# Post-norm attention and ternary feed-forward on one core: TensorE and ScalarE work on score tiles two at a time

**Profile.** How to read it: one execution, slowest core, us unless ns; L and a number is a source line. 1 busy time by engine, 2 the same in 40 slices (tenths; PEclk the granted TensorE clock), 3 DMA queues, 4 the chain that set the end, 5 groups by cost and what they waited for, 6 DMA issues and landing times.

```text
span 980.0 us, 17588 instructions
## 1 busy us (share of the span) xinstructions
PE 918.8 (94%) x5110; PEld 637.5 (65%) x5110; DVE 633.7 (65%) x1008; ACT 680.4 (69%) x1140; POOL 672.0 (69%) x503
## 2 busy tenths in 40 slices
PE   6799899999999999979989989999999999998985
PEld 3558666666666666658776866666666666666874
DVE  1665677777776677744457667777777777773455
ACT  3735988888878888851334598888878888875132
POOL 0007788988888989760341778889898988875034
PEclk9999999999999999999999999999999999999998
DMA  9834798888787887999000579888787787889201
GB/s 254 260 156 113 141 167 156 147 152 152 150 155 144 152 152 145 160 177 346 16 25 23 129 140 165 149 156 158 144 159 148 147 152 150 151 155 194 118 1 43
DMA packets 419814, 142.24 MB, mean 145 GB/s; under 512 B 405596, under 2 KB 413616, under 8 KB 418736
## 3 DMA queue, kind: packets, MB, share of 16 engines
q1 hardware_dynamic: 418160, 131.11, 67.8%
q10 hardware_dynamic: 1024, 8.39, 2.2%
q0 software_dynamic: 576, 2.10, 0.6%
HBM read 24.38 MB, written 8.13 MB: 33 GB/s over the span
## 4 chain that ended last, share of the span: by engine, by line
PE 56%; issue 15%; ACT 10%; DVE 9%; POOL 5%; DMA 2%; ACTq 1%; DVEq 1%; POOLq 0%
PE Sa L1054 14%; PE Sb L1054 12%; PE Oa L1083 9%; DVE nmax L774 5%; ACT P_parts L451 3%; POOL P_parts L385 3%; ACT probs_a L552 3%; PE Sb L1107 2%; PE Tb L1065 2%; PE Sa L1107 2%; DMA Wvo_lo<-wvo_low 2%; POOL g_lo L427 2%; PE Ta L1065 1%; PE Ob L1093 1%; ACT PT_hi L451 1%
## 5 line engine op out<-in xcount | busy, mean ns | idle before, releaser
L385 POOL TENSOR_TENSOR P_parts<-probs_a,P_parts 128x768 f16<-128x768 f32 x128 | 211.5, 1652 | 43.3 <-ACT P_parts L451 42.1
L385 POOL TENSOR_TENSOR P_parts<-probs_b,P_parts 128x768 f16<-128x768 f32 x128 | 211.6, 1655 | 36.8 <-ACT P_parts L451 36.6
L774 DVE TENSOR_REDUCE nmax<-Sb 128x1 f32<-128x1024 f32 x128 | 156.8, 1225 | 58.2 <-PE Sb L1054 58.2
L774 DVE TENSOR_REDUCE nmax<-Sa 128x1 f32<-128x1024 f32 x128 | 154.8, 1210 | 37.8 <-PE Sa L1054 37.7
L1083 PE MATMUL Oa<-PT_dma,V_hi 128*64 128x512 f16 x768 | 132.3, 385 | 0.0
L552 ACT ACTIVATE probs_b<-Sa,nmax 128x1024 f32<-128x1024 f32 x64 | 71.3, 1114 | 68.4 <-DVE nmax L777 68.2
L361 POOL TENSOR_TENSOR turned<-qmul 128x1024 f32<-128x1024 f32 x16 | 38.1, 2402 | 104.0 <-DVE qmul L769 104.0
L451 ACT ACTIVATE P_parts<-probs_a 128x768 f16<-128x768 f32 x128 | 107.8, 842 | 0.4 <-DMA PT_dma<-P_parts 0.4
L451 ACT ACTIVATE P_parts<-probs_b 128x768 f16<-128x768 f32 x128 | 107.3, 840 | 0.0
L1054 PE MATMUL Sa<-K_hi,Q_hi 128*128 128x512 f32 x256 | 93.1, 445 | 10.0 <-ACT probs_b L552 9.3
L1054 PE MATMUL Sb<-K_hi,Q_hi 128*128 128x512 f32 x256 | 93.5, 446 | 7.2 <-ACT probs_a L552 4.5
(11 more groups left out here) (293 smaller groups left out, 1946.0 us busy)
## 6 DMA issues: line engine op xcount, KB each, us to landing
QO<-turned SPq DMA_DIRECT2D x64, 128.0 KB, 2.4
TT<-ternary SPq DMA_DIRECT2D x2, 2304.0 KB, 10.8
PT_dma<-P_parts SPq DMA_TRANSPOSE x256, 3.7
ternary<-tern ACTq DMA_DIRECT2D x1, 2304.0 KB, 8.2
wo<-in_L_attn_w_o_dram SPq DMA_DIRECT2D x4, 512.0 KB, 8.5
xq<-in_L_attn_x_dram SPq DMA_DIRECT2D x2, 1024.0 KB, 10.0
wq_high<-Wq_hi ACTq DMA_DIRECT2D x1, 2048.0 KB, 12.8
Wvo_lo<-wvo_low ACTq DMA_DIRECT2D x2, 1024.0 KB, 8.4
```

What stands on the lines that cost most here:

```text
L385: nc.gpsimd.tensor_tensor(P_parts[:, n % DEEP, 1, :], probs[n % DEEP][:, KP * P:S], P_parts[:, n % DEEP, 0, :], ALU.subtract).then_inc(par ...
L774: nc.vector.tensor_reduce(nmax[:, n % 4:n % 4 + 1], SS[n % 2][:, :], AX.X, ALU.max, negate=True).then_inc(row_max, 1)
```

**Timings so far.**

| what | value |
|---|---|
| median of 3 runs | 987.49 us (984.86 to 988.55) |
| the profiled execution | 981.67 us, its span 980.0 us |
| TensorE (PE) busy | 918.8 us, 94% of the span |
| ScalarE (ACT) busy | 680.4 us, 69% |
| VectorE (DVE) busy | 633.7 us, 65% |
| GpSimd (POOL) busy | 672.0 us, 69% |
| chain of waits that ended last | PE 56%, issue 15%, ACT 10%, DVE 9%, POOL 5%, DMA 2% |
| nmax from a score bank, 128 x 1024 (line 774, DVE) | 1225 and 1210 ns each, 128 each |
| exponent of one tile, 128 x 1024 (line 552, ACT) | 1114 to 1121 ns |
| cast of one tile, 128 x 768 (line 451, ACT) | 840 and 842 ns, 128 each |

**Computes.**

```
c_kv = x @ w_dkv                         # latent of rank 64
c_q = x @ w_dq                           # latent of rank 192
k_r = rope(x @ w_kr)                     # 64, shared by the 16 heads
k = concat(k_r, c_kv @ w_uk)             # 64 + 128 for each head
q = concat(rope(c_q @ w_qr), c_q @ w_uq)
v = c_kv @ w_uv                          # 128 for each head
attn = softmax(q k^T / sqrt(192))
x = layernorm(x + (attn v) @ w_o)
h = silu(x @ w1q^T) * (x @ w3q^T)
x = layernorm(x + h @ w2q^T)
```

**Change tried.** TensorE's order for tiles n and n + 1 was: scores n + 2, transposes n, scores n + 3, transposes n + 1, two blocks of values. It becomes: scores n + 2, scores n + 3, transposes n, transposes n + 1, two blocks of values. ScalarE's order was: exponent n + 1, cast n, exponent n + 2, cast n + 1, eviction of the transposes (PT_hi). It becomes: exponent n + 2, eviction of the transposes, exponent n + 3, casts n + 2 and n + 3. The exponent of tile 1 and the casts of tiles 0 and 1 move ahead of a sequence's first pair, and the load of Wvo_lo at the end of the attention moves by one place. The row of sums (row_out) keeps its place behind the second pair of tiles of a group. VectorE, GpSimd and the DMA queue keep their programs.

```diff
--- before.py
+++ after.py
@@ -594,26 +594,36 @@
                 def pair_act(p, first, last):
                     pair = b * PAIRS + p
                     t0 = pair * TILES
-                    for n in range(TILES):
-                        if first and n == 0:
-                            act_.wait_ge(wq_out, 32)
-                            act_.wait_ge(rope_sum, b * 2 * GROUPS + 2 * GROUPS)
-                        if not (last and n == TILES - 1):
-                            exponent(t0 + n + 1, n + 1)
-                        else:
+                    for n in range(0, TILES, 2):
+                        ahead = not (last and n == TILES - 2)
+                        if last and n == TILES - 4:
+                            exponent(t0 + n + 2, n + 2)
+                            transposed_high(t0 + n + 1, n + 1)
                             act_.wait_ge(scores_ready, b * TILES * PAIRS + TILES * PAIRS)
                             act_.dma_start(Wvo_lo[:, :, :].rearrange("p j d -> p (j d)").bitcast(F),
                                            wvo_low).then_inc(wvo_in, 16)
-                        if first and n == 8:
-                            act_.wait_ge(lat_out, b * 8 * GROUPS + 8 * GROUPS)
-                            for j in range(2):
-                                act_.wait_ge(turned_out[j], b * 64 * GROUPS + 64 * GROUPS)
-                        part_high(t0 + n, n, None if first and n < DEEP else 16 * (t0 // DEEP + n // DEEP))
-                        if n % 2:
-                            transposed_high(t0 + n, n)
-                        if n in (3, 11) and not (first and n == 3):
+                            exponent(t0 + n + 3, n + 3)
+                        else:
+                            if ahead:
+                                exponent(t0 + n + 2, n + 2)
+                            if first and n == 8:
+                                act_.wait_ge(lat_out, b * 8 * GROUPS + 8 * GROUPS)
+                                for j in range(2):
+                                    act_.wait_ge(turned_out[j], b * 64 * GROUPS + 64 * GROUPS)
+                            transposed_high(t0 + n + 1, n + 1)
+                            if ahead:
+                                exponent(t0 + n + 3, n + 3)
+                        if ahead:
+                            for m in (n + 2, n + 3):
+                                part_high(t0 + m, m, None if first and m < DEEP else 16 * (t0 // DEEP + m // DEEP))
+                        if n % 8 == 2 and not (first and n == 2):
                             row_out(pair * 2 + (n // 8) - 1)
 
+                act_.wait_ge(wq_out, 32)
+                act_.wait_ge(rope_sum, b * 2 * GROUPS + 2 * GROUPS)
+                exponent(b * PAIRS * TILES + 1, 1)
+                for n in range(2):
+                    part_high(b * PAIRS * TILES + n, n, None)
                 pair_act(0, True, False)
                 with act_.Fori(1, PAIRS - 1) as p:
                     pair_act(p, False, False)
@@ -1139,18 +1149,20 @@
                 def pair_pe(p, first, last):
                     pair = b * PAIRS + p
                     t0 = pair * TILES
-                    for n in range(TILES):
-                        if not (last and n >= TILES - 2):
-                            scores(t0 + n + 2, (n + 2) % TILES, pair + (n + 2) // TILES)
-                        transpose_probs(t0 + n, pair * (TILES // 2) + n // 2, n, not (last and n >= TILES - 2))
+                    for n in range(0, TILES, 2):
+                        for i in range(2):
+                            if not (last and n == TILES - 2):
+                                scores(t0 + n + i + 2, (n + i + 2) % TILES, pair + (n + 2) // TILES)
+                        for i in range(2):
+                            transpose_probs(t0 + n + i, pair * (TILES // 2) + n // 2, n + i,
+                                            not (last and n == TILES - 2))
                         if first and n == 8:
                             pe.wait_ge(lat_out, b * 8 * GROUPS + 8 * GROUPS)
                         if not (first and n < 8):
                             if n % 8 == 2:
                                 sums_to_rows(pair * 2 + n // 8 - 1)
-                            if n % 2 == 1:
-                                for k in range(n % 8 - 1, n % 8 + 1):
-                                    values(pair * 2 + n // 8 - 1, 1 - n // 8, k)
+                            for k in range(n % 8, n % 8 + 2):
+                                values(pair * 2 + n // 8 - 1, 1 - n // 8, k)
 
                 pe.wait_ge(rope_mul, b * 4 * GROUPS + 4 * GROUPS)
                 scores(b * PAIRS * TILES + 1, 1, b * PAIRS)
```

**Outcome.** Run time went down by 2.8%.

The changed kernel takes 957.73 us (median of 4 runs, 955.75 to 959.96) against 986.17 us; the ratio is 0.972, 95% interval 0.9671 to 0.977. The forecast time was 955 us and its range 938 to 977.

A forecast was written before the change was run, and what follows sets the result against it. The prediction took TensorE to bound the attention. It counted 16 us from fewer changes of kind of work and 17 us from the stall, 33 us off 987, kept nearly all, and forecast 955 us, range 938 to 977.

The forecast's parts named there:

- TensorE sets the pace: In the attention TensorE was taken to set the pace, busy 246.04 of 250 us, with a step of 5.21 us.
- 0.13 us a step from fewer changes between kinds of work, 16 us: TensorE's score tiles back to back and four transposes in one run save 0.13 us in some 124 steps, 16 us.
- The prediction's 0.09: A score tile's first two matmuls take 0.56 us against 0.47 later; with the second tile directly behind, that 0.09 goes.
- A stall in each group, 17 us: Sa's wait for the exponent: earlier eviction brings normalising, next maximum and exponent forward, 0.6 us in some 28 groups, 17 us.
- The way to a slower kernel: Second tile's scores start 0.2 us earlier, their bank freed late; 0.25 us net loss a step gives 1019 us; slower 0.05.
- GpSimd's casts in bursts: Casts of two tiles reach GpSimd together, with 0.3 us of room a step; feared as part of the slower case.
- The sum: Fewer changes of kind of work and the stall together take 33 us off 987, of which nearly all is kept.

**Why the prediction was right in its total and wrong in one of its terms.**

In this part a step is TensorE's work for two score tiles: the tiles themselves, one in bank Sa and one in bank Sb, their transposes, and two blocks of products with the values. In one step of four come the transposes of the row sums ("the step with the sums"), in another VectorE normalises the group of eight tiles before.

**The main cause.** The gain comes from ScalarE's new order alone: with TensorE's program left as it was the kernel takes 0.9704 of its time before (0.9659 to 0.9749), and with both changes 0.9722 (0.9685 to 0.9759), on the same chip. TensorE's new order alone makes the kernel slower, 999.5 us, ratio 1.0113 (1.008 to 1.0146). In the kernel before, Sb starts within 0.07 us of the end of the exponent that frees its bank in 122 of 126 steps: TensorE waits for it each time. With ScalarE's order alone, the exponent of the second tile straight behind the eviction and ahead of both casts, that is left in 9 steps (in the changed kernel in 39, mostly the steps with the sums), and the longer wait for Sa, once a group, goes too.

**TensorE sets the pace: right.** In the stretch from 150 to 400 us it was busy 246.04 of 250 us before and 249.95 after, at a granted clock of 1.00 in both, and the steps went from 5.21 to 4.96 us on average.

**0.13 us a step from fewer changes between kinds of work, 16 us: the size right by luck, the cause wrong.** This is the step that failed. An undisturbed step did go from 4.96 to 4.81 us. But it goes to 4.83 with TensorE's old order, score tile, transposes, score tile, transposes, as soon as ScalarE's is new. The chain of waits gives the second tile Sb 1.54 us before and 1.39 us in both new kernels; the transposes cost 0.22 us a pair, in twos or in fours. What looked like the price of a change was the wait of Sb for the exponent that frees its bank: its last instruction, the read-out of the row sums, ended at 264.46 us for a start at 264.52.

The prediction's 0.09, read from a tile's first two matmuls (0.56 us to the next ones, against 0.47), does go, but buys nothing. From the start of the transposes to Sb's third matmul it was 0.81 us before (264.28 to 265.09) and is 0.68 with ScalarE's order alone (262.92 to 263.60), the slow first pair of matmuls still in it. In the changed kernel the first pair takes 0.45 (258.67 to 259.12), and the 0.22 us of the transposes stand elsewhere in the step: 0.67.

The prediction took the step for undisturbed, and the list of waits has hardly a line against that: the weight loads of Sb waited 3.1 us for ScalarE in 240 us. The Trainium skill, "TensorE: Matmul & The Clock Gate", section "Step-by-step: what each phase is for", says that the next tile's weights load while this tile's matmul runs. The trace agrees for Sb: with ScalarE's new order its weights start at 263.03, beside transposes under way since 262.92, and before they start only with the matmul itself, at 264.52. In the changed kernel they start further ahead, at 268.05 for a matmul at 268.28, while Sa is under way. It does not show this for Sa, the first tile behind the values' products: in 121 to 124 of 126 steps of each kernel its weights start only with its own matmul (267.75 us for both before, 266.78 for both in the changed kernel), whether or not it waits.

A real price of a change of kind does stand in the chain, and the change doesn't touch it: the first score tile behind the values takes 1.58 us in every kernel where it isn't held up, against 1.39. That is no wait for the exponent: with ScalarE's order alone the read-out that frees its bank ended at 260.95 us in one such step, and Sa started at 261.43. That the weights begin so late may be a part of it; no run isolates it.

**A stall in each group, 17 us: the mechanism right, the size too large.** ScalarE evicted the transposes behind a cast, so VectorE's PT_lo (the low half of the transposed exponents) and its normalising came late, and the next maximum, exponent and scores with them. The normalising now starts 0.78 us behind the scores' start, not 1.35, and the step that holds it takes 4.83 us on average, not 5.39. Of these 0.56 us 0.13 to 0.15 are the wait of Sb, which is in the other steps too, so 0.4 us of stall a group went there. The step with the sums lost only 0.10 us, where it lost 0.25 with ScalarE's order alone. The stall's share is then some 12 us of the 26 by which the scoring got shorter. The prediction had the normalising and what follows 0.7 us earlier, where it came 0.57 earlier, and counted on 0.6 us a group out of waits of 1.1. But that 1.1 adds the idle time of the weight loads to that of the matmuls, and the two lie side by side and end together, here in the kernel before:

```profile
272.94 0.19 ACT L552 ACTIVATION_READ_ACCUMULATOR probs_b<-Sa,nmax 128x1 f32 x1
...
273.18 0.30 PEld L1054 LDWEIGHTS Sa<-K_hi,Q_hi 128*128 128x128 f32 x2 [0.85 <-ACT probs_b L552]
273.18 0.73 PE L1054 MATMUL Sa<-K_hi,Q_hi 128*128 128x512 f32 x2 [0.37 <-ACT probs_b L552]
```

TensorE's own loss is the 0.37 us in the last bracket, near the 0.4 that went.

**The place of the eviction is not the whole of it.** With eviction and cast swapped and nothing else, the kernel takes 974.42 us, ratio 0.9871: the stall of Sa is gone. Half of the gain and more, ratio 0.9871 to 0.9704, needs the casts behind both exponents: with the swap alone the exponent of Sb still stands behind a cast, and steps with a wait of Sb take 5.10 to 5.13 us.

**The way to a slower kernel was real.** The prediction feared that the second tile's scores, wanted earlier, would wait for an exponent that comes late. That happens as soon as ScalarE's order is missing: TensorE's order alone has the matmuls of Sb wait 9.8 us in 22 steps from 150 to 390 us, and even with the eviction moved forward the kernel only breaks even, 987.52 us, ratio 0.9988 (0.9958 to 1.0017). The changed kernel pays a little of it in the step with the sums, 5.42 us against 5.27 with TensorE's old order: that cancels what four transposes in one run give elsewhere, 0.02 us a step. The prediction's other fear, GpSimd's casts in bursts, shows no cost: its waits for casts fell from 21.7 to 12.3 us in the same 240 us.

**The sum.** 33 us were counted up and 28 measured. The 16 us came, but from ScalarE's order and not from TensorE's; the 17 were some 12.

**What to carry to other kernels.**

Where two engines pass a pair of buffers back and forth, put the instruction that frees a buffer ahead of all work of the same engine that nobody is waiting for yet; here this order alone was worth 29 us of 989. Before a gap between two matmuls is put down to the change of what TensorE does, look when the last instruction that releases the second one ended, and in many steps: here a start that stood 0.05 us behind that end nearly every time was a wait, even though the list of waits barely shows it. Do not add the idle times of the weight loads and of the matmuls in front of the same tile. And of a change with two halves run each half alone: here one was the whole gain, and the other a loss without it.

**What was not expected of the hardware.**

A release that comes only just too late hides in the records: the tile of six matmuls is put down at 1.54 us of TensorE's time and not at 1.39, and TensorE counts as busy. Switching between 128 x 512 score matmuls and 128 x 128 transposes costs TensorE next to nothing (1.39 us for the tile behind transposes or behind another score tile, 0.02 us in a whole step), whereas the first score tile behind the values' products takes 0.2 us more, 1.58 us.
